# Half of the normalised rows turned by transposing DMAs instead of TensorE

## What was changed

Groups 4 to 7 are no longer transposed on TensorE. ScalarE writes the high half of the normalised rows as they lie, VectorE the rest, into a free part of a tile, and two transposing DMAs for each group turn them into the operand tile, whose layout now has the half h inside the row tile t. The waits of the users follow, and the orders of calls on all engines are set anew, in the loop over the steps too.

```diff
+TURNED = 4
-        xth = half(r_xt[:, :]).rearrange("p (s h t m) -> p s h t m", s=2, h=H, t=T)
+        xth = half(r_xt[:, :]).rearrange("p (s t h m) -> p s t h m", s=2, t=T, h=H)
+        x_cut = half(r_diff[:, :]).rearrange("p (r s n) -> p r s n", r=2, s=2)
...
+            def turn_cut(g):
+                sp.wait_ge(cut_lo, g - TURNED + 1)
+                for place in (HI, LO):
+                    sp.dma_start_transpose(xth[:, place, g * GT:g * GT + GT].rearrange("p t h m -> p (t h) m"),
+                                           x_cut[:, g % 2, place]).then_inc(cut_in[g - TURNED], 16)
...
                 if halves is hwh:
                     turn_attn(0)
                     turn_attn(1)
+                    turn_cut(4)
...
-            for g in range(2, 6):
-                turn_attn(g)
+            turn_attn(2)
+            turn_cut(5)
+            turn_cut(6)
+            turn_attn(3)
+            turn_attn(4)
+            turn_cut(7)
+            turn_attn(5)
...
             def sum_x(g):
-                for h in range(H):
-                    pool.wait_ge(x_lo[h], g + 1)
+                if g < TURNED:
+                    for h in range(H):
+                        pool.wait_ge(x_lo[h], g + 1)
+                else:
+                    pool.wait_ge(cut_in[g - TURNED], 32)
...
             def norm_x1(g):
+                if GB <= g < GB + 2:
+                    act.wait_ge(cut_in[G - 2 + g % 2 - TURNED], 32)
...
+            def cut_high(g):
+                act.wait_ge(xn1_ready, g + 1)
+                if g < TURNED + 2:
+                    act.wait_ge(crow_ready, 1)
+                    act.wait_ge(hw_done, B)
+                else:
+                    act.wait_ge(cut_in[g - TURNED - 2], 32)
+                act.activation(x_cut[:, g % 2, HI], xn1[:, g * GT:g * GT + GT].rearrange("p t d -> p (t d)"),
+                               ACT.Copy).then_inc(cut_hi, 1)
...
+            def cut_low(g):
+                dve.wait_ge(cut_hi, g - TURNED + 1)
+                cut = x_cut[:, g % 2]
+                dve.tensor_tensor(cut[:, LO], xn1[:, g * GT:g * GT + GT].rearrange("p t d -> p (t d)"), cut[:, HI],
+                                  ALU.subtract).then_inc(cut_lo, 1)
...
             def similarity(g):
-                for h in range(H):
-                    pe.wait_ge(x_lo[h], g + 1)
+                if g < TURNED:
+                    for h in range(H):
+                        pe.wait_ge(x_lo[h], g + 1)
+                else:
+                    pe.wait_ge(cut_in[g - TURNED], 32)
```

TensorE's calls of the stage, before and after:

```diff
-            ...; similarity(2); turn_x(4, 1); warm(10); turn_x(4, 0); warm(11); warm(12); warm(13)
-            turn_row(0); warm(14); warm(15); hat(0, 1); hat(0, 0); similarity(3); turn_x(5, 0); turn_x(5, 1)
-            hat(1, 0); hat(1, 1); spread_top(1); mix(0, 0); mix(0, 1); batch_row(1); similarity(4); turn_x(6, 0)
...
+            similarity(2); warm(11); warm(12); warm(13); turn_x(3, 1); warm(14); warm(15); hat(0, 1); turn_row(0)
+            hat(0, 0); similarity(3); hat(1, 0); spread_top(1); hat(1, 1); mix(0, 0); batch_row(1); similarity(4)
+            mix(0, 1); turn_row(1); mix(1, 0); similarity(5); hat(2, 1); hat(2, 0); spread_top(2); mix(1, 1)
...
```

More of the change, by code:

```diff
@@ L245, in build @@
         wqv_in = sem("wqv_in")
+        cut_hi = sem("cut_hi")
+        cut_lo = sem("cut_lo")
+        cut_in = [sem(f"cut_in{g}") for g in range(TURNED, G)]
         ident_set = sem("ident_set")
@@ L531, in weights_low @@
                     pool.tensor_tensor(dh[:, d % DISP_RING, LO], disp[:, d % DISP_RING], dh[:, d % DISP_RING, HI], ALU.subtract).then_inc(disp_lo, 1)
[L532 to L545, removed]
+            root(0, 0); root(0, 1); sum_x(0); root(0, 2); root(0, 3); root(0, 4); root(0, 5); root(0, 6); phi_low(0)
@@ new lines, in _ @@
+            phi_low(1); gated_low(0); sum_x(1); root(0, 7); gated_low(1); phi_low(2); sum_x(2); root(1, 0)
+            gated_low(2); sum_x(3); phi_low(3); gated_low(3); sum_x(4); root(1, 1); root(1, 2); gated_low(4); sum_x(5)
+            less(2); gated_low(5); root(1, 3); sum_x(6); less(3); gated_low(6); root(1, 4); sum_x(7); less(4)
+            root(1, 5); gated_low(7); less(5); root(1, 6); less(6); root(1, 7); less(7); own_low(0); sums(0)
+            totals(0); sums(1); totals(1); sums(2); totals(2); sums(3); totals(3); sums(4); weights_low(2)
@@ new lines, in _ @@
+            weights_low(3); totals(4); own_low(1); sums(5); totals(5); weights_low(4); sums(6); weights_low(5)
+            sums(7); totals(6); totals(7); own_low(2); sums(8); sums(9); totals(8); weights_low(6); totals(9)
+            sums(10); weights_low(7); totals(10); sums(11); weights_low(8); weights_low(9); weights_low(10); sums(12)
+            totals(11); totals(12); own_low(3); sums(13); weights_low(11); sums(14); totals(13); totals(14)
+            weights_low(12); sums(15); weights_low(13); totals(15); sums(16); weights_low(14); sums(17)
@@ L760, in _ @@
[L760 to L769 removed]
+            norm_x(0); context_copy(); x_high(0, 1); x_high(0, 0); norm_x(1); hq_high(); x_high(1, 0); attn_exp(0)
@@ new lines, in _ @@
+            logs(17); logs(18); caps(20); weights(18); weights_high(17); exps(19); logs(19); weights_high(18)
+            weights(19); exps(20); weights(20); caps(21); slots_copy(20); weights_high(19); logs(20); weights_high(20)
+            exps(21); logs(21); caps(22); y_high(22); exps(22); caps(23); weights(21); weights_high(21); logs(22)
+            exps(23); weights(22); weights_high(22); weights(23); weights_high(23); logs(23)
+            for turn in range(WOVEN, STEPS, MT):
+                caps(turn); exps(turn); caps(turn + 1); exps(turn + 1); logs(turn); caps(turn + 2); weights(turn)
+                exps(turn + 2); logs(turn + 1); weights_high(turn); weights(turn + 1); weights_high(turn + 1)
+                caps(turn + 3); logs(turn + 2); exps(turn + 3); weights(turn + 2); caps(turn + 4); exps(turn + 4)
+                logs(turn + 3); weights_high(turn + 2); caps(turn + 5); weights(turn + 3); weights_high(turn + 3)
+                exps(turn + 5); slots_copy(turn + 4); logs(turn + 4); caps(turn + 6); weights(turn + 4)
+                weights_high(turn + 4); weights(turn + 5); logs(turn + 5); exps(turn + 6); logs(turn + 6)
+                caps(turn + 7); y_high(turn + 6); weights(turn + 6); exps(turn + 7); weights_high(turn + 5)
@@ L1005, in _ @@
-            log_sums(14); most(17); log_sums(15); log_sums(16); cuts(17); most(18); y_bias(14); cuts(18); log_sums(17)
-            most(19); log_sums(18); cuts(19); most(20); cuts(20); log_sums(19); most(21); cuts(21); y_low(15)
-            log_sums(20); most(22); log_sums(21); most(23); cuts(22); y_bias(22); cuts(23); y_low(23); log_sums(22)
-            log_sums(23)
+            stats_x(0); wsim_copy(); stats_x(1); sim_weights(); x_low(0, 0); context_row(); x_low(0, 1); context_low()
+            sim_most(0); stats_x(2); x_low(1, 0); attn_divide(0); stats_x(3); attn_low(0); x_low(1, 1); stats_x(4)
@@ new lines, in _ @@
+            x_low(2, 0); sim_most(1); batch_top_local(0); values_low(); w3_low(); x_low(2, 1); row_cut(0)
+            attn_divide(1); stats_x(5); attn_low(1); stats_x(6); x_low(3, 0); cut_low(4); stats_x(7); row_copy(0)
+            sim_most(2); cut_low(5); gate(0, 0); gate(0, 1); attn_divide(2); bar(0); x_low(3, 1); attn_low(2)
+            gate_weights(0); sim_most(3); batch_top_local(1); wx_low(0); attn_divide(3); row_cut(1); gate(1, 0)
+            attn_low(3); gate(1, 1); cut_low(6); sim_most(4); add_x1(0, 0); row_copy(1); attn_divide(4); bar(1)
@@ new lines, in _ @@
+            add_x1(0, 1); attn_low(4); stats_x1(0); gate_weights(1); sim_most(5); batch_top_local(2); gate(2, 1)
+            gate(2, 0); row_cut(2); wx_low(1); add_x1(1, 0); add_x1(1, 1); attn_divide(5); row_copy(2); stats_x1(1)
+            gate(3, 0); gate(3, 1); cut_low(7); attn_low(5); add_x1(2, 1); bar(2); add_x1(2, 0); sim_most(6)
+            stats_x1(2); gate(4, 1); gate_weights(2); gate(4, 0); xn2_low(0); wx_low(2); attn_divide(6); add_x1(3, 1)
+            add_x1(3, 0); attn_low(6); stats_x1(3); sim_most(7); gate(5, 1); batch_top_local(3); gate(5, 0)
@@ new lines, in _ @@
+            row_cut(3); attn_divide(7); row_copy(3); bar(3); gate_weights(3); add_x1(4, 0); attn_low(7); gate(6, 1)
+            gate(6, 0); add_x1(4, 1); own_copy(0, 0); stats_x1(4); x1_low(2); wx_low(3); add_x1(5, 1); add_x1(5, 0)
+            stats_x1(5); gate(7, 0); gate(7, 1); x1_low(3); add_x1(6, 0); add_x1(6, 1); stats_x1(6); x1_low(4)
+            own_copy(0, 1); add_x1(7, 0); x1_low(5); add_x1(7, 1); stats_x1(7); own_copy(0, 2); x1_low(6)
+            own_copy(0, 3); own_copy(1, 0); xn2_low(1); own_copy(1, 1); own_copy(1, 2); own_low(0); most(0); cuts(0)
@@ new lines, in _ @@
+            most(1); x1_low(7); cuts(1); most(2); cuts(2); own_copy(1, 3); most(3); cuts(3); log_sums(2)
```

(48 more changed lines are left out.)

122 lines of the change are left out of this document (42 added, 80 removed).

## What the kernel has to compute

```python
def attn(x, ctx):                       # x: layernorm of (4, 1024, 256), ctx: (4, 77, 256)
    Sim = (x @ w1)[:, :, None] + (ctx @ w2)[:, None, :] + einsum('bid,bjd->bij', x * w3, ctx) + b_sim
    hat = einsum('bij,bjd->bid', softmax(Sim, axis=2), ctx)
    bar = einsum('bi,bid->bd', softmax(max(Sim, axis=2), axis=1), x)
    return concat([x, hat, x * hat, x * bar], -1) @ W_qv + b_qv
def ffn(x):                             # 64 experts of 32 slots
    logits = einsum('bmd,dnp->bmnp', x, phi)
    slots = einsum('bmd,bmnp->bnpd', x, softmax(logits, axis=0))
    y = einsum('bnpd,nde->bnpe', slots, W) + b
    return einsum('bnpd,bmnp->bmd', y, softmax(logits over all slots))
x = x + attn(layernorm(x), ctx)
out = x + ffn(layernorm(x))
```

## Where the time went without the edit

| | |
|---|---|
| time, median of 2 runs | 365.26 us (365.05 to 365.46) |
| profiled execution, its time | 364.84 us |
| its span, slowest core | 362.8 us (cores: 358.7 to 362.8) |
| granted TensorE clock, core mean | 0.989 to 0.995 |
| PE busy | 331.2 us (91%) |
| DVE busy | 297.5 us (82%) |
| POOL busy | 272.8 us (75%) |
| ACT busy | 270.4 us (75%) |
| chain that ended last | PE 62%, DVE 13%, POOL 7%, ACT 7%, issue 6%, DMA 4% |

### Profiler output for the unedited kernel

One profiled execution on the slowest core, in us unless ns is written; L12 is line 12 of the kernel. 1 busy time (PEld: TensorE's weight loads), 2 busy tenths in 40 slices (PEclk: granted clock), 3 DMA queues, 4 the chain that ended last, 5 costly groups with the idle time before them and its releaser, 6 DMA issues.

```text
span 362.8 us, 8650 instructions; the slowest of 8 cores (358.7 to 362.8 us)
## 1 busy us (share of the span) xinstructions
PE 331.2 (91%) x3109; PEld 267.2 (74%) x3109; DVE 297.5 (82%) x526; ACT 270.4 (75%) x603; POOL 272.8 (75%) x299
## 2 busy tenths in 40 slices
PE   3886889999998899989788999999999999999995
PEld 3746668777776557657576878878878878888773
DVE  2788997989888679999778989888888888889823
ACT  2675886687474477996788978898888888888860
POOL 4245478869999646987679988998978978969850
PEclk9998999999999999999899999999999999999999
DMA  6999231123063437999350537108017026044001
GB/s 162 241 297 215 64 31 32 31 45 73 2 118 58 88 78 209 314 203 144 59 99 4 159 104 238 25 2 258 6 28 237 3 77 185 2 144 120 2 0 60
DMA packets 65845, 38.21 MB, mean 105 GB/s; under 512 B 40860, under 2 KB 65239, under 8 KB 65547
## 3 DMA queue, kind: packets, MB, share of 16 engines
q1 hardware_dynamic: 65785, 37.65, 43.4%
q10 hardware_dynamic: 18, 0.00, 0.0%
HBM read 26.53 MB, written 0.52 MB: 75 GB/s over the span
## 4 chain that ended last, share of the span: by engine, by line
PE 62%; DVE 13%; POOL 7%; ACT 7%; issue 6%; DMA 4%; SPq 1%; DVEq 0%; ACTq 0%; POOLq 0%
PE log_ps L1193 25%; PE slot_ps L1210 10%; PE out_ps L1241 6%; DMA r_x<-in_x 4%; PE misc_ps L1227 4%; POOL r_diff L479 3%; PE slot_ps L1153 2%; PE slot_ps L1157 2%; PE misc_ps L1153 2%; PE misc_ps L1157 2%; ACT r_diff L565 2%; PE out_ps L1090 2%; DVE r_at L957 2%; POOL r_gate L517 2%; PE log_ps L1135 1%
## 5 line engine op out<-in xcount | busy, mean ns | idle before, releaser
L1193 PE MATMUL log_ps<-r_phi,r_x 128*128 128x256 f16 x1152 | 133.8, 274 | 7.9 <-DVE r_at L957 7.8
L1193 PEld LDWEIGHTS log_ps<-r_phi,r_x 128*128 128x128 f16 x1152 | 112.5, 98 | 25.0 <-issue 11.0
L517 POOL TENSOR_TENSOR r_gate<-r_at 128x512 f32<-128x512 f32 x64 | 83.4, 1305 | 20.7 <-ACT r_at L696 20.6
L941 DVE TENSOR_REDUCE r_attn<-log_ps 128x256 f32<-128x768 f32 x64 | 61.0, 953 | 13.9 <-PE log_ps L1193 12.9
L957 DVE SCALAR_TENSOR_TENSOR r_at<-r_attn,log_ps 128x768 f32<-128x768 f32 x64 | 60.7, 950 | 2.2 <-POOL r_gate L517 0.6
L949 DVE SCALAR_TENSOR_TENSOR r_ctx<-r_at,r_ctx 128x256 f32<-128x256 f32 x64 | 50.8, 799 | 11.1 <-ACT r_ctx L710 8.4
L696 ACT ACTIVATE r_at<-r_at 128x768 f32<-128x768 f32 x64 | 53.1, 832 | 2.3 <-DVE r_at L957 1.0
L525 POOL TENSOR_TENSOR r_ctx<-r_gate 128x256 f32<-128x256 f32 x64 | 49.4, 776 | 6.3 <-DVE r_ctx L949 5.4
L1210 PE MATMUL slot_ps<-r_diff,r_own 128*128 128x256 f16 x384 | 50.7, 275 | 0.0
L531 POOL TENSOR_TENSOR r_diff<-r_cut,r_diff 128x256 f16<-128x256 f32 x64 | 44.6, 701 | 7.7 <-ACT r_diff L718 7.6
L1210 PEld LDWEIGHTS slot_ps<-r_diff,r_own 128*128 128x128 f16 x384 | 37.0, 99 | 8.0 <-issue 2.9
(11 more groups left out here) (144 smaller groups left out, 592.5 us busy)
## 6 DMA issues: line engine op xcount, KB each, us to landing
r_w<-in_L_ffn_W SPq DMA_DIRECT2D x8, 2048.0 KB, 11.4
r_x<-in_x SPq DMA_DIRECT2D x7, 512.0 KB, 13.7
r_own<-in_L_ffn_phi SPq DMA_DIRECT2D x1, 2048.0 KB, 15.7
r_diff<-in_L_ffn_b SPq DMA_DIRECT2D x32, 64.0 KB, 7.2
r_w<-in_L_xattn_W_qv SPq DMA_DIRECT2D x1, 1024.0 KB, 9.6
r_x<-in_x SPq DMA_DIRECT2D x4, 128.0 KB, 2.9
out<-r_x SPq DMA_DIRECT2D x4, 128.0 KB, 1.8
r_w<-in_ctx SPq DMA_DIRECT2D x1, 308.0 KB
```

The lines of the kernel that those rows point to most:

```text
L517: pool.tensor_tensor(pair_sum[:, s % 2], e[:, 0:2], e[:, 2:4], ALU.add).then_inc(pair_ready, 1)
L941: dve.tensor_reduce(top[:, s % 2], diffs_ps[s % 2].rearrange("p b n -> p n b"), AX.X, ALU.max).then_inc(diff_top, 1)
L1193: last = pe.matmul(diffs_ps[s % 2][:, b - 1], dxt[:, g, xs, t, h], phh[:, ws, h, c * CW:c * CW + CW], start=(n == 0 and h == 0), stop=(n = ...
```

## Forecast, written ahead of the run

TensorE and VectorE were taken to bind almost together from 40 to 80 us. At most 5.5 + 2.5 = 8 us leave TensorE, about half counted: 365.3 less 4 gives 361.3 us, range 356.5 to 365.5.

## Measured

Slower: a run takes 0.99% more time than it did.

The changed kernel takes 370.37 us (median of 16 runs) where the kernel before takes 365.46 us (median of 15). The ratio of the two is 1.0099 with a 95% interval of 1.0067 to 1.013: slower by one per cent, some 3.6 us, and not faster. The plain medians differ by more because they also hold the executions in which a die ran at a lower clock, of which the changed kernel had more, and which the ratio leaves out.

What follows compares the result with a forecast made beforehand.

Steps and rivals of the forecast that it cites:

- 32 transposes leave TensorE: Between about 40 and 100 us, TensorE loses 5.5 us of transposes and part of a 2.5 us wait, at most 8 us.
- Half of the gain is held back by VectorE and GpSimd: At the end of the 40 to 100 us stretch both keep their load and pace it, so about 4 us counted.
- VectorE trades 5.4 us for 5.2: Eight subtractions from PSUM (677 ns each) become four of SBUF rows (1293 ns each) on VectorE: no net change.
- The turns start as soon as the rows are normalised: Eight DMA transposes of about 3.2 us each on a nearly idle queue start well ahead of similarity(4) to (7).
- The reordered loop: Main loop after 125 us, two thirds of the span: only reordered, counted as nothing, perhaps a microsecond or two either way.
- My strongest way to the other side: Waits for cut rows block later copies in one in-order queue; mix(0) and gates start some 5 us later, ending at 370 us.

## Looking back

### Why the prediction was wrong

I forecast 361.3 us, in a range of 356.5 to 365.5. The kernel took 370.37 us by the plain median, and by the ratio 1.0 per cent (0.67 to 1.3) more than the kernel before. The main cause, as far as it is shown: turning the rows early by DMA and the new orders of calls that came with it make TensorE wait for more than its saved transposes are worth. It has two parts of about equal size. With only the calls of the loop and the steps just ahead of it put back in their old order, the kernel took 1.0046 of the time before instead of 1.0099, so about half of the loss is that late order; this half is shown. The other half is in the front, the stretch ahead of the loop. There, with the old late order, the last gate (VectorE's product for group 7) starts 2.7 us later after the first attention maximum than before (89.1 instead of 86.4 us), although TensorE has 5.5 us less to do. That it is lost there is shown; by which call is not. The DMA turning with all the old orders took 2.6 per cent more than the kernel before, so the new front order is not simply worse: it makes the turning cheaper than the old one does. The new front order without the DMA turning was not run, so what each of them costs by itself stays open.

Point by point:

- **32 transposes leave TensorE, worth about 4 us: right in kind and nearly in size.** 11.0 us of transposes became 5.3, and the wait of 2.5 us for the turning banks went. With the transposes done again on TensorE and all else left, the last gate came 3.1 us later and the ratio was 1.012 instead of 1.0046. So a saving exists, of about 3 us at most.
- **Half of the gain is held back by VectorE and GpSimd: not borne out for GpSimd.** Four microseconds taken off GpSimd moved the start of the loop by 0.1 us. Two waits of 1.4 and 1.3 us for it went, but another one, for the exponentials of the row maxima, grew from 0.5 to 1.7 us. GpSimd is busy 18.5 of 20 us from 80 to 100 us and still does not set the time alone.
- **VectorE trades 5.4 us for 5.2: nothing. Right by durations, wrong as a rule.** In the changed kernel the four cuts take 1254 ns on average. But they read two SBUF operands where the old ones read one from PSUM: with the same cuts in the old places, where they meet GpSimd's work, a cut of 1.22 us took 3.16. With the late order the same, the DMA turning cost 2.6 per cent in the old front order and 0.46 in the new one.
- **The turns start as soon as the rows are normalised, well ahead of their users, and the sum holds nothing for what this delays: the step that failed.** The turned rows did arrive in time, 3.3 us after issue. But to be early, their cuts and norms stand ahead of group 2's attention on ScalarE and VectorE, which are full there. The attention weights of group 2 are ready 4.9 us later (25.9 instead of 21.0 us), TensorE stands idle 4.5 us before the similarity of group 3, and its clock, full before, is halved on every core for 3.4 or 6.8 us twice between 32 and 53 us. The gates of group 2 are 4 to 5 us late. Nearly all of this is made good by group 3 (0.1 us is left with the old late order), and by group 7 the gates are 2.7 us late again. Taken one at a time, shrinking the cuts' own work gained 0.4 us, and filling the gap, so that its clock fall went, gained nothing (where the fall was twice as long, the last gate was 1.2 us later). Putting the attention of group 2 first delayed the first gates by 3.5 us and ended later. No single call is the cause that I could show. What the first clock fall costs was not tested, and which of the other moves costs the rest stays open.
- **The reordered loop: nothing, or a microsecond or two either way. This is the second step that failed: the size was in that range and I left it out of the sum.** It is worth 0.5 of the 1.0 per cent, some 1.9 us. From the first maximum of the loop to the end every core took 224.8 us with the old late order, 225.5 to 226.5 us with the new. Three cores without a clock fall between 60 and 355 us took 225.5 or 225.6 us. The other five took 226.4 or 226.5 us, with three falls to half (1.2 GHz) of 3.4 us each at about 130, 188 and 208 us, behind idle times of TensorE of 2.3 to 2.5 us. The Trainium skill, "TensorE: Matmul & The Clock Gate", section "HAM oscillation — how this bites in real kernels", warns of idle gaps that drop the clock. The trace agrees in kind (0.79 granted in the stretches behind the waits, 1.00 in the same stretches before), but the waits here are shorter than the gaps of that section, and the same wait left three cores at full clock; the measurement decides.
- **My strongest way to the other side, 370 us, came near the right time by luck.** I had the copies of the context values stuck behind the new turns in SyncE's queue. In the trace ScalarE waits 0.27 us for a copy there, and the gates are late for the reasons above.

### What to carry to other kernels

Work taken off the pacing engine is worth what its removal brings minus what the new path takes from the engines that feed it; a transfer that must start early pulls its preparation ahead of work that was on time. Put the removed work back as a dummy, beside the new path: that one run separated a saving of some 3 us from a cost of nearly 6 (2.7 and 3.1) at the last gate. Mind where the dummy stands, since in a gap it costs less. When a change comes with a new order of calls, run each without the other. In a kernel with four nearly full engines, judge a new order by its worst core: with a wait that had grown by 1 us, one core of eight ran at half clock for 6.8 us and set the time. And before a delay is put down to the clock, look for a core whose clock did not fall.

### What the runs showed of the hardware

- A VectorE subtraction of two SBUF operands, 128x1024, took 1.22 us alone and 3.15 to 3.16 us when it met a GpSimd operation of 2.1 us that had just begun. One of 128x512 that reads one operand from PSUM took 680 ns in both cases. GpSimd's operations of four columns did not hold it up. A GpSimd subtraction that began 0.24 us into one of these took 3.10 us instead of 2.13.
- The same idle time of TensorE, 2.5 us near 187 us, was followed by half clock on five cores and by full clock on three. With 1.5 us before the last batch row instead of 0.5 (core 4), seven of eight cores ran at half clock for 3.4 or 6.8 us near 95 us, and with 0.5 none did. The eighth waited 1.9 us and kept its clock, and its last gate was as late as theirs.
- Not every fall of the clock costs: with 3.4 us at half clock near 46 us gone, the last gate came at the same time to 0.5 us on three cores. Where the fall was 6.8 us long, the gate was 1.2 us later.
